# Last slots of an attention and MLP kernel: shifts by matmul, halved exponentials and division, and a new order of the closing work

**Profiler page.** The page is one execution under the profiler, slowest core; times in us unless marked ns, Lnnn a source line. Parts: engine busy times, 40 slices in busy tenths (PEclk is TensorE's granted clock), DMA queues, the critical chain, the costliest instruction groups (busy, mean ns, idle before and its releaser), DMA issues.

```text
span 317.9 us, 7156 instructions; the slowest of 8 cores (315.0 to 317.9 us)
## 1 busy us (share of the span) xinstructions
PE 278.1 (87%) x2486; PEld 173.7 (55%) x2494; DVE 231.0 (73%) x854; ACT 224.8 (71%) x448; POOL 186.9 (59%) x209
## 2 busy tenths in 40 slices
PE   8899889989869789977989989989989999899784
PEld 3455344333514335665656657657657667567573
DVE  6699997888766546797776776766866857966454
ACT  7333277667628887686789699699698798786741
POOL 6527143853343899849869659659659658740010
PEclk9997599999989999999999999999999999999999
DMA  7336565455102000011101111101101101211101
GB/s 165 118 106 153 159 143 155 130 145 159 53 3 99 4 0 19 18 36 41 28 16 34 36 27 38 30 12 39 38 4 41 36 4 41 50 31 29 41 3 33
DMA packets 15315, 18.38 MB, mean 58 GB/s; under 512 B 5013, under 2 KB 10915, under 8 KB 15279
## 3 DMA queue, kind: packets, MB, share of 16 engines
q1 hardware_dynamic: 14863, 17.73, 21.3%
q10 hardware_dynamic: 416, 0.20, 0.2%
HBM read 10.97 MB, written 2.10 MB: 41 GB/s over the span
## 4 chain that ended last, share of the span: by engine, by line
PE 38%; ACT 23%; DVE 17%; issue 11%; POOL 5%; DMA 4%; SPq 1%; another core or an unknown queue 1%; ACTq 0%; POOLq 0%; DVEq 0%
ACT PX L1310 5%; PE ps L479 5%; PE ps L647 5%; DVE ps L953 5%; PE ps L589 4%; PE ps L764 3%; PE ps L544 3%; DVE PX L1017 3%; PE ps L698 3%; PE ps L662 3%; PE ps L561 3%; ACT L1206 2%; PE ps L682 2%; ACT RAW L1300 2%; PE ps L541 2%
## 5 line engine op out<-in xcount | busy, mean ns | idle before, releaser
L953 DVE CUSTOM_DVE_ANT_0 ps<-ps,causal 128x512 f32<-128x512 f32 (+3 forms) x128 | 59.5, 519 | 10.3 <-PE ps L544 9.1
L1536 POOL TENSOR_TENSOR inv<-ss,nhalf 128x16 f32<-128x16 f32 x16 | 46.9, 2929 | 1.3
L1552 POOL TENSOR_TENSOR RS<-RAW,rot 128x512 f32<-128x512 f32 x32 | 41.1, 1290 | 1.8 <-ACT RAW L1300 1.7
L1310 ACT ACTIVATE PX<-PX,nm 128x128 f32<-128x128 f32 x128 | 39.1, 392 | 0.0
L544 PE MATMUL ps<-KA,QA 96*128 96x512 bf16 (+1 forms) x112 | 31.4, 337 | 5.2 <-DVE nmax L953 4.4
L561 PE MATMUL ps<-QA,KA 128*128 128x384 bf16 (+3 forms) x120 | 30.3, 305 | 4.2 <-ACT PT L1264 2.1
L1264 ACT ACTIVATE opened<-ps 128x512 f32<-128x512 f32 (+1 forms) x48 | 23.3, 533 | 13.3 <-PE ps L561 11.1
L1017 DVE CUSTOM_DVE_ANT_0 PX<-ps,band 128x128 f32<-128x128 f32 x128 | 28.2, 285 | 5.6 <-PE ps L682 5.5
L1264 ACT ACTIVATE PT<-ps 128x512 f32<-128x512 f32 (+1 forms) x48 | 23.1, 532 | 12.1 <-PE ps L561 7.3
L647 PE MATMUL ps<-wqkv,ZT 128*128 128x512 f32 x64 | 30.8, 603 | 0.9 <-ACT ZT L1275 0.9
L1300 ACT COPY RAW<-ps 128x1024 f32<-128x1024 f32 x16 | 16.2, 1012 | 16.9 <-PE ps L647 16.9
(11 more groups left out here) (157 smaller groups left out, 699.5 us busy)
## 6 DMA issues: line engine op xcount, KB each, us to landing
V_even<-V_odd SPq DMA_DIRECT2D x32, 130.0 KB, 2.3
QA<-parts SPq DMA_DIRECT2D x24, 96.0 KB
KA<-parts SPq DMA_DIRECT2D x24, 96.0 KB
wqkv<-in_wqkv SPq DMA_DIRECT2D x2, 768.0 KB, 5.2
parts<-opened SPq DMA_DIRECT2D x2, 384.0 KB, 2.8
parts<-opened SPq DMA_DIRECT2D x6, 128.0 KB
w<-in_w SPq DMA_DIRECT2D x1, 682.0 KB
RS<-in_head_rope SPq DMA_DIRECT2D x1, 512.0 KB, 4.3
```

Source lines behind the costliest of these rows:

```text
L953: ins = v.tensor_tensor_reduce(for_max(x)[:, c0:c0 + w], for_max(x)[:, c0:c0 + w], causal[:, S - w:S], -1.0, -NEG, ALU.add, ALU.min, nmax[ ...
L1310: ins = a.activation(PX[:, h * P:(h + 1) * P], PX[:, h * P:(h + 1) * P], ACT.Exp, bias=nm[:, h:h + 1], scale=-1.0)
L1536: g.tensor_tensor(inv[m % 2][:, :], ss[:, :], nhalf[:, :], ALU.pow).then_inc(inv_ready, 1)
L1552: ins = g.tensor_tensor(turned[:, w, :, :, :], by_half[:, w, :, :, :], table[:, w, :, :].unsqueeze(1).to_broadcast([P, H2, 2, E2 // 2]), A ...
```

**Starting point.**

- time, median of 3 runs: 321.13 us (320.7 to 321.35)
- profiled execution: its time, and the span of its slowest core: 319.67 us, 317.9 us
- spans of the 8 cores: 315.0 to 317.9 us
- granted TensorE clock, mean by core: 0.970 to 0.976
- TensorE busy: 278.1 us, 87%
- VectorE busy: 231.0 us, 73%
- ScalarE busy: 224.8 us, 71%
- GpSimd busy: 186.9 us, 59%

**Computes.**

```python
x = L0_attn_x                                  # (16, 512, 128), float32
x = x + attn(layernorm(x), wq, wk, wv, wo)     # 16 heads of 8, causal, rotary
x = x + ffn(layernorm(x), ...)                 # ffn = two layers of:

def _layer(x, wqkv, qs, ksc, wo, lg, lb, w1, b1, w2, b2):
    h = shift_token(x)                  # second half of the width comes from the token before
    q, k, v = split(h @ wqkv)           # 8 heads of 64
    q, k = l2norm(q) * qs, l2norm(k) * ksc
    q, k = rotary_xpos(q, k)
    o = local_attention(q, k, v)        # window 64, softmax over 128 keys
    x = x + o @ wo
    h = shift_token(x)
    h = (h - mean) / sqrt(var + 1e-5) * lg + lb
    a, g = split(h @ w1 + b1)           # 2 x 341
    x = x + (a * gelu(g)) @ w2 + b2
    return x
```

**Patch.** Item 14 now also gets its shifted half from the pair of matmuls, and its two DMAs go. For item 15 the exponentials signal after four heads and after eight, the transposes and the copy of the probabilities go in two halves, and so does the division by the sums. Item 14's attention output is copied after the first exponential of item 15. The gates of piece 6 (items 12 and 13), its Gelus and the copy ahead of them move behind item 15's probabilities, with a Gelu table load of its own. In the closing part the order changes: the first tile of the last piece comes forward, and the down projection of piece 6 and its addition come just before the last tile's. The stores follow that order.

```diff
-        last_sum = [bank[:, 0:P] for bank in (a_ps, m_ps)]
+        last_sum = [m_ps[:, 2 * D:2 * D + P], m_ps[:, 0:P]]
@@ sync
-                    if pos == 3 and before is not None and before < ITEMS - 1:
+                    if pos == 3 and before is not None and before < ITEMS - HT:
                         shift_tokens(before)
...
-                if l == L - 1:
+                if l == L - 1 and s < LAST_SLOT:
                     put_out(z, h * HT, HT, DOWN_AT[s] - PIECES // L + 1)
-            for n in range(HT):
-                put_out(LANES - 1, NT - HT + n, 1, LANES * HALVES + n)
+            put_out(LANES - 1, NT - HT, 1, LANES * HALVES - 1)
+            put_out(LANES - 1, NT - 2 * HT, HT, LANES * HALVES)
+            put_out(LANES - 1, NT - 1, 1, LANES * HALVES + 1)
@@ tensor
+            def last_turn_p(s):
+                m = ITEMS - 1
+                pe.wait_ge(exp_ready, m + s + 1)
+                turn(ps[:, banks(m) + s, :],
+                     lambda j: PX[:, (s * PAIR2 + j) * P:(s * PAIR2 + j + 1) * P]).then_inc(p_tr, 1)
...
+                    if m == ITEMS - 1 and h == PAIR2 - 1:
+                        mm.then_inc(o_mm, 1)
...
             def last_gates(n):
                 pe.wait_ge(lx_ready, n + 1)
-                pe.wait_ge(on_ready, ITEMS - HT + n + 1)
+                pe.wait_ge(on_ready, ITEMS - HT + 2 * n + 1)
...
+            def last_ups(n):
                 for c, (c0, w) in enumerate(CH):
                     mm = pe.matmul(last_up[n][0:w, c * P:(c + 1) * P], w1[:, L - 1, c0:c0 + w],
...
             def last_down(n):
-                if n == 0:
-                    pe.wait_ge(z_out, PIECES - 1)
-                else:
+                if n:
                     pe.wait_ge(z_acc, ITEMS)
...
-                if now is not None:
+                if now == ITEMS - 1:
+                    last_turn_p(0)
+                    last_shifting(ITEMS - HT)
+                    last_turn_p(1)
+                elif now is not None:
                     turn_p(now)
...
-                if first is not None:
+                if first is not None and s < LAST_SLOT - 1:
                     gates(first)
...
             attend(ITEMS - 1)
+            last_turn(0)
+            gates(PIECES - 2)
             turn_o(ITEMS - 1, LAST_SLOT)
+            last_gates(0)
+            merge(ITEMS - 1)
             last_chunk(PIECES - 2)
-            merge(ITEMS - 1)
-            last_turn(0)
+            last_shifting(ITEMS - 1)
+            last_ups(0)
             ups(PIECES - 2)
-            last_shifting()
-            last_gates(0)
+            last_turn(1)
+            last_down(0)
+            last_gates(1)
+            last_ups(1)
             down(PIECES - 2)
-            last_turn(1)
-            last_gates(1)
-            last_down(0)
             last_down(1)
@@ vector
+            def last_over_sums(g):
+                m, heads = ITEMS - 1, slice(g * PAIR2 * E2, (g + 1) * PAIR2 * E2)
+                v.wait_ge(o_mm, m + g + 1)
+                v.reciprocal(rec2[:, g, :], out_ps(m)[:, g, :, E2]).then_inc(rec_ready, 1)
+                v.wait_ge(rec_ready, m + g + 1)
+                v.wait_ge(o_tr, m)
+                v.tensor_tensor(ON[:, heads].rearrange("p (h e) -> p h e", e=E2), out_ps(m)[:, g, :, 0:E2],
+                                rec2[:, g, :].unsqueeze(2).to_broadcast([P, PAIR2, E2]),
+                                ALU.mult).then_inc(on_ready, 1)
...
             tile_moments(ITEMS - 2)
-            over_sums(ITEMS - 1)
             tile_normalise(ITEMS - 2)
-            gate_up(PIECES - 2, 2)
+            for g in range(2):
+                last_over_sums(g)
             add_heads(ITEMS - 1)
             tokens(ITEMS - 1)
             shifted_tokens(ITEMS - 1)
             tile_moments(ITEMS - 1)
+            gate_up(PIECES - 2, 2)
+            tile_normalise(ITEMS - 1)
+            last_gate_up(0)
             gate_up(PIECES - 2, 0)
             gate_up(PIECES - 2, 1)
-            tile_normalise(ITEMS - 1)
+            last_add(0)
+            last_gate_up(1)
             add_mlp(PIECES - 2)
-            for n in range(HT):
-                last_gate_up(n)
-                last_add(n)
+            last_add(1)
@@ scalar
+            def load_gelu():
+                a.activation(spare[:, 1:2], nhalf[:, 0:1], ACT.Gelu)
...
+                    if m == ITEMS - 1 and h == PAIR2 - 1:
+                        ins.then_inc(exp_ready, 1)
+                    if m == ITEMS - 1 and h == 0:
+                        o_over(m - 1)
...
+            def last_p_over(s):
+                m = ITEMS - 1
+                a.wait_ge(p_tr, m + s + 1)
+                a.wait_ge(o_mm, m)
+                a.copy(PT[:, s, :, :].rearrange("p j c -> p (j c)"), ps[:, banks(m) + s, :]).then_inc(pt_ready, 1)
...
-                if before is not None:
+                if before is not None and now != ITEMS - 1:
                     o_over(before)
                 if now is not None:
                     exps(now)
+                if now == ITEMS - 1:
+                    for half in range(2):
+                        last_p_over(half)
                 if first is not None:
                     half_over(first)
+                if now == ITEMS - 1:
+                    load_gelu()
...
-                if first is not None:
+                if first is not None and s < LAST_SLOT - 1:
                     gelus(first, (0, 1))
...
+            last_over(0)
             o_over(ITEMS - 1)
+            gelus(PIECES - 2, (0, 1))
             gelus(PIECES - 2, (2,))
-            for n in range(HT):
-                last_over(n)
-                last_gelus(n)
+            last_gelus(0)
+            last_over(1)
+            last_gelus(1)
```

More of the change, by code:

```diff
@@ L690, in turn_p @@
                 mm.then_inc(p_tr, 1)
+            def last_turn_p(s):
[3 more added lines that the diff above has]
+                     lambda j: PX[:, (s * PAIR2 + j) * P:(s * PAIR2 + j + 1) * P]).then_inc(p_tr, 1)
             def attend(m):
-                pe.wait_ge(pt_ready, m + 1)
+                pe.wait_ge(pt_ready, m + 2 if m == ITEMS - 1 else m + 1)
                 pe.wait_ge(v_moved, 16 * 2 * (m + 1))
@@ L700, in attend @@
                                        start=True, stop=True)
+                    if m == ITEMS - 1 and h == PAIR2 - 1:
+                        mm.then_inc(o_mm, 1)
                 mm.then_inc(o_mm, 1)
             def turn_o(m, s):
-                pe.wait_ge(on_ready, m + 1)
+                pe.wait_ge(on_ready, m + 2 if m == ITEMS - 1 else m + 1)
                 pe.wait_ge(*past(z_acc, m))
@@ L791, in last_gates, with last_shifting @@
                 mm.then_inc(lup_mm, 1)
-            def last_shifting():
-                l, z, tt = place(ITEMS - 1)
+            def last_shifting(m):
+                l, z, tt = place(m)
                 pe.wait_ge(rest_in, 16 * (N_REST + 2))
-                pe.wait_ge(z_acc, ITEMS)
+                pe.wait_ge(z_acc, m + 1)
                 for n in range(2):
@@ L1048, in shifted_tokens @@
                 l, z, tt = place(m)
-                if m == ITEMS - 1:
-                    v.wait_ge(last_shift, 1)
+                if m >= ITEMS - HT:
+                    v.wait_ge(last_shift, m - (ITEMS - HT) + 1)
                     v.bn_stats(stats[z][:, tt, 6:12], last_shifted).then_inc(tile_stats, 1)
@@ L1068, in tile_normalise @@
                 v.wait_ge(tile_rstd, m + 1)
-                second = last_shifted if m == ITEMS - 1 else xn[:, D // 2:D]
+                second = last_shifted if m >= ITEMS - HT else xn[:, D // 2:D]
                 for c0, src in ((0, Z[z][:, tt, 0:D // 2]), (D // 2, second)):
@@ L1421, in _ @@
                     first_over(LAST_LANE)
-                if now is not None:
+                if now is not None and now < ITEMS - 1:
                     p_over(now)
```

**After the run.** Change in run time: -1.1%.

The changed kernel takes 317.6 us (median of 6 runs, 316.29 to 318.63) against 320.98 us for the one before (6 runs, 320.7 to 321.35): ratio 0.9893, 95% interval 0.9864 to 0.9922. That is 3.4 us less, and by the interval between 2.5 and 4.4 us less (321 times the distance from 1). The forecast was 319.4 us in a range of 318.4 to 320.6.

A forecast was written before the change was run, and what follows sets the result against it. The prediction took a chain of short waits in the last 20 us, not a full engine, as the bound; playing the durations through took 1.7 us off, 321.13 - 1.7 = 319.4 us, range 318.4 to 320.6.

The forecast's parts named there:

- the sum: Forecast for the kernel's end: the last addition ends near 314.3 instead of 315.97 us, so 1.7 us come off.
- What stands behind the last tile's transpose: After that transpose, piece 6's 1.60 us down projection returns, partly hidden under the last tile's gates; first tile's work done early.
- The merge and the last shift move by the same amount: After item 15's division: its output projection and the last shifting matmuls come 0.7 to 0.8 us earlier, like the division.
- Division 0.7 to 0.8 us earlier: Item 15's attention: division in halves keeps the gain of the earlier probabilities' copy and ends 0.7 to 0.8 us earlier.
- copy of the probabilities 0.8 us earlier: Item 15's softmax: half the transposes run under the exponentials, the 1.01 us copy goes in halves and ends 0.8 us earlier.
- VectorE sits behind the DMA, so the division starts only after that: Tile 14's shifted half: its 2.88 us DMA lands at 301.38 and holds up in-order VectorE, so tile 15's division ends at 302.96.
- The other side: Closing part: down projection wholly behind the last tile's Gelus adds 1.6 us, chain shortened only 0.8; 321.9 us, no own chance.
- The table load: Gelu table load for piece 6 on ScalarE: its 1.28 us go ahead of need.

**Why the prediction was wrong.**

**The sign was right, the size was not.** 1.7 us were forecast and 3.4 us measured, 3.0 of them in the stretch from item 15's first score matmul to the last addition (22.1 us before, 19.1 us after, the same on all eight cores). The time fell below the range. Of the 1.3 us that the sum missed in this stretch, some 0.5 us had been missed by the end of item 15's division (by the softmax sums), 0.4 us more by the last shift, and 0.6 us came behind the last tile's transpose; between the shift and the transpose the sum had 0.2 us too much.

**The main cause is the new closing order**, that is, in which order the engines take the ready pieces of work after item 15's attention. With everything up to that attention changed and the closing order of before, the stretch is 21.56 us: only 0.6 of 3.0 us are left, although the division still ends 1.26 us earlier than before. Set side by side, the traces of that kernel and of the changed one show where the 2.4 us lie: 1.1 us up to the statistics of the last tile (item 15); 0.8 us from there to its transpose, which no longer waits for the down projection of piece 6 (items 12 and 13); 1.2 us from the transpose to the end of the last tile's products on VectorE, which no longer stand behind the first tile's addition; and 0.7 us the other way from there to the end, where the down projection and the addition of piece 6 now stand. In the changed order the late place of the down projection pays: moved ahead of the last tile's transpose again, with the piece's products and addition on VectorE, it makes the stretch 21.0 us, 1.9 us longer, as the tile had been normalised 3.1 us before ScalarE got it. The last chunk (the third part of piece 6's first MLP projection) moved ahead of item 15's merge (its output projection) again gives 19.69 us, 0.57 us longer. The new closing order by itself, on the kernel before, was not run.

**What stands behind the last tile's transpose (mis-sized, the largest part of the miss).** The prediction let the transpose come 1.8 us earlier and the end 1.7 us, so behind it the sum lost 0.1 us: the down projection was to return there, against the first tile's work done early, and neither had a price of its own. The transpose came 2.50 us earlier and the end 3.0 us, so 0.5 us were won behind it (4.93 us from the transpose to the end in place of 5.43 us). The first tile's down projection and addition, which had stood ahead of the last tile's products, gave 1.2 us (products done 3.0 us after the transpose and not 4.2). The down projection of piece 6 and its addition cost 0.7 us (1.9 us from the products to the end and not 1.2), and not 1.60: TensorE does 0.9 us of it while VectorE makes the last tile's products. The run with the down projection ahead of the transpose shows both: 3.0 us and then 1.2 us.

**"The merge and the last shift move by the same amount" as the division (right for the merge, wrong for the shift).** The division ended 1.26 us earlier, the merge 1.22 us, and the last tile's statistics began 1.65 us earlier. Between the merge and the shifting matmuls there now stands the last chunk (0.86 us), where a short transpose, a gap and piece 6's ups (another part of that projection, 1.10 us) had stood (1.30 us in all). This was in the diff, and the sum had no term for it.

**Division 0.7 to 0.8 us earlier, copy of the probabilities 0.8 us earlier (right in mechanism, short in size).** Measured were 1.26 us and 1.01 us. The prediction let the division only keep the copy's gain; done in halves it also ended 0.80 us behind the attention and not 1.05 us. Without any halves the stretch is 20.27 us, so they are worth 1.15 us.

**VectorE sits behind the DMA, so the division starts only after that (wrong as a cause).** The chain of before does lead through the DMA (2.88 us), but the attention, which the division needs too, ended within 0.1 us of the work that waited for it. With the shift by matmuls as the only change the kernel gains nothing: stretch 22.05 us, ratio 1.0003 with an interval of 0.9974 to 1.0031. The DMA's removal is a condition and no gain. Put back into the changed kernel the two DMAs make the stretch 23.1 to 24.4 us and the kernel slower than before (1.0038, 1.0014 to 1.0061), since everything else had moved ahead of the landing. The Trainium skill, "DMA: Bandwidth & Descriptors", section "Anatomy of one DMA — SWDGE (gpsimd) path", puts a fixed part of about 2.0 us on a transfer on that path, mostly completion. This one, which SyncE and not GpSimd issued, took 2.88 us to the landing after an issue of 0.65 us, so the row does not test that figure.

**The other side came in its order, but not at its price.** It had the down projection wholly behind the last tile's Gelus, with the piece's addition after it, for 1.6 us more. So it ran: TensorE took it at 312.09 us, when those Gelus ended (312.08), and the piece's addition stands on the chain behind it. But VectorE was at its last products from 312.12 to 312.98, so the cost was 0.7 us, and the chain ahead was shorter by 3.7 us and not by 0.8. The table load ended before the Gelus needed it, as forecast.

The single amounts (everything up to the attention 0.6, closing order 2.4, halves 1.15, down projection 1.9, last chunk 0.57) aren't to be added: each is what the rest of the kernel gains with it or loses without it.

**What to carry to other kernels.**

At the end of a pipeline with fixed orders, ask for each engine which instruction stands in front of the one that the longest remaining chain needs, and put the piece with the short remaining chain into the waits of the one with the long one. Price such a move by the part that does not fit into the wait (here 0.7 us for a down projection of 1.60 us and an addition), and price the wait that it ends as well: the largest term of the closing order here, 1.2 us, was work of the first tile that had stood on VectorE ahead of the last tile's. Before crediting a removed wait on the chain, look at what ends next to it: a gain behind it shows only when that is shortened too, and then the wait can turn from free into the dearest thing in the kernel.

**What the runs showed of the hardware.**

With the two DMAs of item 14 put back into the changed kernel TensorE stood still for 2.6 us. On one core it was busy 1.15 us of 2 from 300 to 302 us at granted clock 1.00, and 0.20 us from 302 to 304 us, where the clock read 0.73; after that it read 0.50 for 4 us, which is the lower of its two levels (1.2 GHz of 2.4), and the same four gate matmuls took 1.92 us and not 1.03 us. All cores lost it, but not for equally long: one was back at 1.00 13.6 us into its stretch and ended it at 23.14 us, another still read 0.57 from 13.8 to 15.8 us and ended at 24.33 us. The Trainium skill, "TensorE: Matmul & The Clock Gate", section "What's actually happening", has a gate that halves the array's clock by how busy the array has been lately, with no level between; the two levels agree with the trace, where the values between are averages over a stretch. So a wait near the end costs itself and then some: behind the division, which the wait had made 2.8 us late on every core, the rest took 1.2 us longer than in the changed kernel on five cores and 2.4 us longer on three.

It needs no wait of that length. In the changed kernel without halves TensorE was busy 0.90 us from 300 to 302 us on one core, its longest wait there was 1.10 us, and the clock read 0.54 in the next 2 us; that core's stretch was 21.73 us. Another core with the same 0.90 us kept 1.00, and the seven others ended at 20.27 us. The changed kernel kept 1.00 through all windows of its slowest core from 292 us on, and TensorE's longest wait from 299 us on was 0.7 us. Whether fuller waits make this loss rarer over many executions wasn't measured.

The spread between cores goes with the clock too, earlier on: on the cores of the changed kernel's profiled execution with mean clock 0.967 or 0.968 item 15 begins at 295.1 to 295.8 us, on those with 0.978 at 290.7 to 292.4 us. That is 2.7 to 5.1 us, as much as the whole change or more, and the slowest core sets the time. This is why the stretch, and not the span, tells the variants apart here.
